# Cross-attention stack, layer 3: each head pair's pass in two units of four batches, groups of two batches

### What is the reference?

```python
def _cross_attention(q_in, kv_in, wq, bq, wk, bk, wv, bv, wo, bo, bias_k, bias_v):
    qh = (q_in @ wq + bq).reshape(b, q_len, H, K)          # H, K = 16, 128
    kh = (kv_in @ wk + bk).reshape(b, t, H, K)
    vh = (kv_in @ wv + bv).reshape(b, t, H, K)
    kh = jnp.concatenate([kh, jnp.broadcast_to(bias_k, (b, 1, H, K))], axis=1)
    vh = jnp.concatenate([vh, jnp.broadcast_to(bias_v, (b, 1, H, K))], axis=1)
    logits = jnp.einsum('bqhk,bthk->bhqt', qh, kh) / scale
    weights = jax.nn.softmax(logits, axis=-1)
    ctx = jnp.einsum('bhqt,bthk->bqhk', weights, vh).reshape(b, q_len, H * K)
    return ctx @ wo + bo

def _forward(...):
    x = x + _cross_attention(_layer_norm(x, ln1_scale, ln1_offset), xf_1, ...)
    x = x + _cross_attention(_layer_norm(x, ln2_scale, ln2_offset), xf_2, ...)
    h = _layer_norm(x, ln_mlp_scale, ln_mlp_offset)
    return x + gelu(h @ w_fc1 + b_fc1, approximate=False) @ w_fc2 + b_fc2
```

### Which lines change?

A pass is cut into two units of four batches. A unit has four groups of two batches: head 0, head 1, then the same for the other two batches. In each of its four slots a unit emits the scores of this group, the transpose of the group before, this group's probabilities, then a projection, the context of the group before, and another projection. The two projections of a slot are keys in slot 0, outputs of the unit before in slot 1, values in slot 2 and queries in slot 3. Probabilities get four buffers in place of three and their transposes three in place of two; a head has one bank for its context. The joins and the last MLP's list follow by half: the norm of half 0 stands beside the attention of half 1.

```diff
--- before.py
+++ after.py
@@ -21,7 +21,8 @@
 LN_EPS, LN2_EPS = 1e-5, 1e-6
 BIG = 2.0 ** 127
 LARGEST = 3.4e38
-EXPS = 3
+EXPS = 4
+PROBS = 3
 SLOTS = 6
 TURNED = 4
 VW = 32
@@ -30,7 +31,6 @@
 H3 = 16
 HG3 = 2
 T3 = P + 1
-GROUPS3 = [(0, 3), (3, 6), (6, 8)]
 
 
 STACK_1 = [("L1_xattn_q_b", 2), ("L1_xattn_k_b", 2), ("L1_xattn_fc_b", 8), ("L2_xattn_bq", 2), ("L2_xattn_bk", 2),
@@ -112,40 +112,71 @@
 HEADS_ATT = H3 // HG3
 PASSES = 2 * HEADS_ATT
 
-PASS = [("S3", 0, (0, 0)), ("q3", 0, (1, 0)), ("P3", 0, (0, 0)), ("T3", -1, (1, 2)), ("q3", 0, (1, 1)), ("PV3", -1, (1, 1)), ("W3", 1, 0), ("v3", 0, 1),
-        ("S3", 0, (0, 1)), ("v3", 0, 2), ("P3", 0, (0, 1)), ("T3", 0, (0, 0)), ("k3", 0, (1, 0)), ("PV3", -1, (1, 2)), ("v3", 0, 3),
-        ("S3", 0, (0, 2)), ("k3", 0, (1, 1)), ("P3", 0, (0, 2)), ("T3", 0, (0, 1)), ("W3", 1, 1), ("out3", -1, 0), ("PV3", 0, (0, 0)), ("W3", 1, 2),
-        ("out3", -1, 1),
-        ("S3", 0, (1, 0)), ("out3", -1, 2), ("P3", 0, (1, 0)), ("T3", 0, (0, 2)), ("out3", -1, 3), ("row3", 1, 0), ("PV3", 0, (0, 1)), ("WO3", 0, 0),
-        ("S3", 0, (1, 1)), ("k3", 1, (0, 0)), ("P3", 0, (1, 1)), ("T3", 0, (1, 0)), ("k3", 1, (0, 1)), ("PV3", 0, (0, 2)), ("q3", 1, (0, 0)),
-        ("S3", 0, (1, 2)), ("q3", 1, (0, 1)), ("P3", 0, (1, 2)), ("T3", 0, (1, 1)), ("PV3", 0, (1, 0)), ("v3", 1, 0)]
-
-
-def pass_order(p, early):
-
-    att, local = divmod(p, HEADS_ATT)
+UNITS = 2 * PASSES
+
+
+def groups_of(u):
+
+    p, half = divmod(u, 2)
+    return [(p, (hh, 2 * half + j)) for j in range(2) for hh in range(HG3)]
+
+
+def unit_order(u, without=()):
+
+    p, half = divmod(u, 2)
     order = []
-    for what, dp, i in PASS:
-        if dp == -1 and local == 0 or dp == 1 and p == PASSES - 1 or dp == 1 and local == HEADS_ATT - 1 and what == "q3":
-            continue
-        if (what, p + dp, i) not in early:
-            order.append((what, p + dp, i))
+
+    def put(what, at):
+        if at is not None and (what,) + at not in without:
+            order.append((what,) + at)
+
+    here, past = groups_of(u), groups_of(u - 1)[-1] if u else None
+    q, nh = divmod(u + 1, 2)
+    keys = [(q, (hh, nh)) if q < PASSES else None for hh in range(HG3)]
+    values = [(q, 2 * nh + e) if q < PASSES else None for e in range(2)]
+    outs = [((u - 1) // 2, 2 * ((u - 1) % 2) + e) if u else None for e in range(2)]
+    fillers = [[("k3", at) for at in keys], [("out3", at) for at in outs], [("v3", at) for at in values], [("q3", at) for at in keys]]
+    for n in range(4):
+        put("S3", here[n])
+        put("T3", here[n - 1] if n else past)
+        put("P3", here[n])
+        put(*fillers[n][0])
+        put("PV3", here[n - 1] if n else past)
+        put(*fillers[n][1])
+        if half == 0 and p + 1 < PASSES and n in (0, 2):
+            put("W3", (p + 1, 1 if n == 0 else 2))
+        if half == 1 and p + 1 < PASSES and n == 0:
+            put("W3", (p + 1, 0))
+            put("row3", (p + 1, 0))
+        if half == 0 and n == 1:
+            put("WO3", (p, 0))
     return order
 
 
 ATTEND2 = attention_order(2, {2: two("x2", 1), 4: [("q2", 1, 0)], 5: [("q2", 1, 1), ("bias", 1, 2)],
                               21: two("ctx2", 0), 22: [("o2", 0, 0)], 23: [("o2", 0, 1)], 24: [("n3", 0, 0), ("W3", 0, 1)], 25: [("y3", 0, 0)],
                               26: [("n4", 0, 0), ("W3", 0, 2)], 27: [("y4", 0, 0), ("W3", 0, 0)], 28: [("h3", 0, (0, 0)), ("h3", 0, (0, 1))],
-                              29: [("bias3", 0, 0), ("row3", 0, 0)], 32: [("k3", 0, (0, 0))], 33: [("k3", 0, (0, 1))], 34: [("q3", 0, (0, 0))],
-                              35: [("k3", 0, (1, 0))], 36: [("v3", 0, 0)]})
-JOIN_1 = (two("ctx2", 1) + [("v3", 0, 1), ("o2", 1, 0), ("o2", 1, 1), ("k3", 0, (1, 1)), ("n3", 1, 0), ("v3", 0, 2), ("y3", 1, 0), ("v3", 0, 3),
-          ("n4", 0, 1), ("q3", 0, (1, 0)), ("y4", 0, 1), ("h3", 0, (1, 0)), ("h3", 0, (1, 1)), ("q3", 0, (0, 1)), ("bias3", 0, 1)])
-EARLY_2 = [("k3", 8, (1, 0)), ("k3", 8, (1, 1)), ("v3", 8, 1), ("v3", 8, 2), ("v3", 8, 3), ("q3", 8, (0, 0)), ("q3", 8, (0, 1))]
-JOIN_2 = [("T3", 7, (1, 2)), ("k3", 8, (1, 0)), ("PV3", 7, (1, 1)), ("out3", 7, 0), ("out3", 7, 1), ("PV3", 7, (1, 2)), ("n4", 1, 0), ("v3", 8, 1),
-          ("out3", 7, 2), ("out3", 7, 3), ("y4", 1, 0), ("n4", 1, 1), ("v3", 8, 2), ("v3", 8, 3), ("h3", 1, (0, 0)), ("h3", 1, (0, 1)), ("y4", 1, 1),
-          ("k3", 8, (1, 1)), ("q3", 8, (0, 0)), ("h3", 1, (1, 0)), ("h3", 1, (1, 1)), ("q3", 8, (0, 1)), ("bias3", 1, 0), ("bias3", 1, 1)]
-JOIN_3 = [("PV3", 15, (1, 1)), ("out3", 15, 0), ("out3", 15, 1), ("T3", 15, (1, 2)), ("n4", 2, 0), ("PV3", 15, (1, 2)), ("out3", 15, 2), ("out3", 15, 3),
-          ("y4", 2, 0), ("h3", 2, (0, 0)), ("h3", 2, (0, 1)), ("n4", 2, 1), ("bias3", 2, 0)]
+                              29: [("bias3", 0, 0), ("row3", 0, 0)], 32: [("k3", 0, (0, 0))], 33: [("k3", 0, (1, 0))], 34: [("v3", 0, 0)],
+                              35: [("q3", 0, (0, 0))], 36: [("v3", 0, 1)]})
+JOIN_1 = (two("ctx2", 1) + [("q3", 0, (1, 0)), ("o2", 1, 0), ("o2", 1, 1), ("S3", 0, (0, 0)), ("n3", 1, 0), ("S3", 0, (1, 0)), ("P3", 0, (0, 0)),
+          ("k3", 0, (0, 1)), ("T3", 0, (0, 0)), ("P3", 0, (1, 0)), ("y3", 1, 0), ("k3", 0, (1, 1)), ("PV3", 0, (0, 0)), ("n4", 0, 1), ("W3", 1, 1),
+          ("S3", 0, (0, 1)), ("T3", 0, (1, 0)), ("P3", 0, (0, 1)), ("v3", 0, 2), ("PV3", 0, (1, 0)), ("S3", 0, (1, 1)), ("T3", 0, (0, 1)), ("y4", 0, 1),
+          ("P3", 0, (1, 1)), ("v3", 0, 3), ("W3", 1, 2), ("PV3", 0, (0, 1)), ("h3", 0, (1, 0)), ("k3", 1, (0, 0)), ("h3", 0, (1, 1)), ("bias3", 0, 1),
+          ("T3", 0, (1, 1)), ("k3", 1, (1, 0)), ("q3", 0, (0, 1)), ("PV3", 0, (1, 1)), ("q3", 0, (1, 1)), ("WO3", 0, 0)])
+JOIN_2 = [("S3", 7, (0, 2)), ("T3", 7, (1, 1)), ("P3", 7, (0, 2)), ("k3", 8, (0, 0)), ("PV3", 7, (1, 1)), ("k3", 8, (1, 0)), ("W3", 8, 0), ("row3", 8, 0),
+          ("S3", 7, (1, 2)), ("T3", 7, (0, 2)), ("P3", 7, (1, 2)), ("out3", 7, 0), ("PV3", 7, (0, 2)), ("out3", 7, 1), ("n4", 1, 0),
+          ("S3", 7, (0, 3)), ("T3", 7, (1, 2)), ("P3", 7, (0, 3)), ("v3", 8, 0), ("PV3", 7, (1, 2)), ("v3", 8, 1),
+          ("S3", 7, (1, 3)), ("T3", 7, (0, 3)), ("P3", 7, (1, 3)), ("y4", 1, 0), ("k3", 8, (0, 1)), ("PV3", 7, (0, 3)), ("k3", 8, (1, 1)), ("W3", 9, 1),
+          ("T3", 7, (1, 3)), ("v3", 8, 2), ("PV3", 7, (1, 3)), ("h3", 1, (0, 0)), ("h3", 1, (0, 1)), ("bias3", 1, 0), ("v3", 8, 3), ("W3", 9, 2),
+          ("q3", 8, (0, 0)), ("out3", 7, 2), ("S3", 8, (0, 0)), ("q3", 8, (1, 0)), ("out3", 7, 3), ("P3", 8, (0, 0)), ("n4", 1, 1),
+          ("S3", 8, (1, 0)), ("T3", 8, (0, 0)), ("P3", 8, (1, 0)), ("S3", 8, (0, 1)), ("PV3", 8, (0, 0)), ("T3", 8, (1, 0)), ("P3", 8, (0, 1)), ("y4", 1, 1),
+          ("S3", 8, (1, 1)), ("PV3", 8, (1, 0)), ("k3", 9, (0, 0)), ("T3", 8, (0, 1)), ("P3", 8, (1, 1)), ("row3", 9, 0), ("WO3", 8, 0),
+          ("h3", 1, (1, 0)), ("h3", 1, (1, 1)), ("bias3", 1, 1), ("k3", 9, (1, 0)), ("PV3", 8, (0, 1)), ("T3", 8, (1, 1)), ("q3", 8, (0, 1)), ("PV3", 8, (1, 1)),
+          ("q3", 8, (1, 1))]
+JOIN_3 = [("S3", 15, (0, 2)), ("T3", 15, (1, 1)), ("P3", 15, (0, 2)), ("k3", 15, (1, 1)), ("PV3", 15, (1, 1)), ("S3", 15, (0, 3)), ("T3", 15, (0, 2)),
+          ("P3", 15, (0, 3)), ("q3", 15, (1, 1)), ("out3", 15, 0), ("out3", 15, 1), ("n4", 2, 0), ("PV3", 15, (0, 2)), ("S3", 15, (1, 2)), ("T3", 15, (0, 3)),
+          ("P3", 15, (1, 2)), ("v3", 15, 3), ("S3", 15, (1, 3)), ("PV3", 15, (0, 3)), ("y4", 2, 0), ("T3", 15, (1, 2)), ("P3", 15, (1, 3)), ("PV3", 15, (1, 2)),
+          ("h3", 2, (0, 0)), ("h3", 2, (0, 1)), ("T3", 15, (1, 3)), ("PV3", 15, (1, 3)), ("bias3", 2, 0)]
 
 
 def last_mlp():
@@ -157,23 +188,32 @@
         if t >= 2:
             order.append(("down4", 0, t - 2))
         if t == 1:
+            order += [("out3", 15, 2), ("out3", 15, 3), ("n4", 2, 1)]
+        if t == 3:
             order += [("y4", 2, 1), ("bias3", 2, 1)]
-        if t == 3:
+        if t == 5:
             order += [("h3", 2, (1, 0)), ("h3", 2, (1, 1))]
         if t == MT + 1:
             order.append(("add4", 0, 0))
     return order + [("add4", 0, 1)]
 
 
-SPLIT3_AT = {9: 0, 10: 1, 11: 2, 12: 3}
+SPLIT3_AT = {19: 0, 21: 1, 23: 2, 25: 3}
+EARLY_1, EARLY_2, LATE_3 = set(ATTEND2 + JOIN_1), set(JOIN_2), set(JOIN_3)
 LAYER3 = []
-for p in range(PASSES):
-    LAYER3 += pass_order(p, set(ATTEND2 + JOIN_1) if p == 0 else EARLY_2 if p in (7, 8) else ())
-    if p in SPLIT3_AT:
-        LAYER3.append(("F3", 0, SPLIT3_AT[p]))
-    if p == HEADS_ATT - 1:
+for u in range(1, UNITS - 1):
+    if u == 2 * HEADS_ATT - 1:
         LAYER3 += JOIN_2
+    elif u != 2 * HEADS_ATT:
+        LAYER3 += unit_order(u, EARLY_1 if u < 3 else EARLY_2 if 2 * HEADS_ATT - 2 <= u < 2 * HEADS_ATT + 2 else LATE_3 if u == UNITS - 2 else ())
+    if u in SPLIT3_AT:
+        LAYER3.append(("F3", 0, SPLIT3_AT[u]))
 ORDER = FIRST + ATTEND1 + MLP_A + MLP_B + ATTEND2 + JOIN_1 + LAYER3 + JOIN_3 + last_mlp()
```

(93 more changed lines are left out.)

### What did one profiled run look like?

The page is one execution under the profiler, slowest core; times in us unless marked ns, Lnnn a source line. Parts: engine busy times, 40 slices in busy tenths (PEclk is TensorE's granted clock), DMA queues, the critical chain, the costliest instruction groups (busy, mean ns, idle before and its releaser), DMA issues.

```text
span 962.7 us, 17751 instructions
## 1 busy us (share of the span) xinstructions
PE 876.9 (91%) x6223; PEld 740.5 (77%) x6223; DVE 566.6 (59%) x1807; ACT 427.5 (44%) x1096; POOL 299.0 (31%) x344
## 2 busy tenths in 40 slices
PE   7898989989998785999999999878999999997798
PEld 5765677865555474899999999767999999997687
DVE  3576756545777754556555565564655565554464
ACT  3354732225765503554454444325455544543131
POOL 8145821106654602222212221232223322122110
PEclk9997979998998996999999999988999999999799
DMA  9300000010000100111011102301201210100001
GB/s 271 100 2 1 2 1 1 2 39 17 2 2 1 33 2 11 47 54 56 12 57 44 56 14 54 132 12 45 47 21 45 56 55 12 51 16 1 1 1 44
DMA packets 33573, 34.15 MB, mean 35 GB/s; under 512 B 3286, under 2 KB 32640, under 8 KB 33488
## 3 DMA queue, kind: packets, MB, share of 16 engines
q1 hardware_dynamic: 32144, 31.60, 11.0%
q0 software_dynamic: 1344, 1.44, 0.7%
HBM read 31.97 MB, written 1.05 MB: 34 GB/s over the span
## 4 chain that ended last, share of the span: by engine, by line
PE 68%; DVE 9%; issue 2%; ACT 2%; POOL 1%; DVEq 0%; ACTq 0%; POOLq 0%
PE bank L225 14%; PE bank L227 13%; PE bank L226 13%; PE bank L1375 6%; PE bank L1356 6%; PE bank L1271 3%; PE bank L1362 3%; PE bank L1281 2%; DVE E L834 2%; PE bank L1295 1%; PE bank L1301 1%; DVE stats L860 1%; PE bank L1404 1%; PE bank L1406 1%; PE bank L1405 1%
## 5 line engine op out<-in xcount | busy, mean ns | idle before, releaser
L663 POOL TENSOR_TENSOR E<-E,rs 128x384 f32<-128x384 f32 (+1 forms) x96 | 72.7, 757 | 364.1 <-DVE rs L1095 363.9
L771 ACT ACTIVATE E<-bank,nm 128x129 f32<-128x129 f32 x256 | 91.5, 365 | 189.0 <-DVE nm L1089 189.0
L615 POOL TENSOR_TENSOR E<-E,nm 128x512 f32<-128x512 f32 x96 | 97.8, 1042 | 86.6 <-DVE nm L834 86.5
L834 DVE CUSTOM_DVE_ANT_0 E<-bank,mask 128x128 f32<-128x128 f32 x384 | 84.9, 286 | 24.0 <-PE bank L1271 23.9
L225 PE MATMUL bank<-wo,ctxT 128*128 128x256 f32 x256 | 79.1, 309 | 5.9 <-DVE ctxT L1099 5.3
L735 ACT ACTIVATE E<-E 128x512 f32<-128x512 f32 x96 | 59.2, 630 | 49.2 <-POOL E L615 49.2
L1375 PE MATMUL bank<-PT,v 128*128 128x128 f32 x512 | 75.5, 282 | 1.6 <-ACT PT L672 1.6
L225 PE MATMUL bank<-w_v,cT 128*128 128x256 f32 x256 | 76.6, 299 | 0.3 <-issue 0.3
L1375 PEld LDWEIGHTS bank<-PT,v 128*128 128x128 f32 x512 | 70.7, 198 | 6.0 <-ACT PT L672 2.2
L1356 PE MATMUL bank<-kT,qT 128*128 128x129 f32 x512 | 75.1, 280 | 0.0
L227 PE MATMUL bank<-wo,ctxT 128*128 128x256 f32 x256 | 74.1, 289 | 0.0
(11 more groups left out here) (276 smaller groups left out, 2321.7 us busy)
## 6 DMA issues: line engine op xcount, KB each, us to landing
wst_q<-in_L_xattn_wq_dram SPq DMA_DIRECT2D x16, 256.0 KB, 3.0
wst_k<-in_L_xattn_wk_dram SPq DMA_DIRECT2D x16, 256.0 KB, 4.1
wst_v<-in_L_xattn_wv_dram SPq DMA_DIRECT2D x16, 256.0 KB, 4.3
wo_st<-in_L_xattn_wo_dram SPq DMA_DIRECT2D x16, 256.0 KB, 2.8
v_row<-in_L_xattn_bv_dram SPq DMA_DIRECT2D x16, 128.0 KB, 3.7
bias_v_row<-in_L_xattn_bias_v_dram SPq DMA_DIRECT2D x16, 128.0 KB, 4.3
oz<-in_ctx_dram SPq DMA_DIRECT2D x2, 512.0 KB, 9.1
x_all<-in_x_dram SPq DMA_DIRECT2D x2, 512.0 KB, 11.5
```

What stands on the lines that cost most here:

```text
L615: nc.gpsimd.tensor_tensor(E[:, t % SLOTS], E[:, t % SLOTS], nm[:, t % SLOTS, :, None].broadcast_to([P, 4, P]), ALU.subtract).then_inc(S["s ...
L663: nc.gpsimd.tensor_tensor(e, e, rs3[:, G % EXPS, 0:nb, None].broadcast_to([P, nb, P]), ALU.mult).then_inc(N["P_ready"], 1)
L771: last = nc.scalar.activation(E3[:, G % EXPS, b, :], Sb[G % 2][:, b * T3:(b + 1) * T3], ACT.Exp, scale=SCALE3, bias=nm3[:, G % EXPS, b:b + ...
L834: last = nc.vector.tensor_tensor_reduce(E[:, t % SLOTS, at], Sb[e][:, at * P:(at + 1) * P], masks[layer][:, h * NB + batch], -L["scale"], ...
```

### What were the times without the change?

| | |
|---|---|
| median of three runs | 965.36 us (962.67 to 965.52) |
| profiled execution | 964.48 us, span 962.7 us |
| PE busy | 876.9 us (91%) |
| DVE busy | 566.6 us (59%) |
| ACT busy | 427.5 us (44%) |
| POOL busy | 299.0 us (31%) |

### What happened to the run time?

The kernel now needs 9.5% more time.

The changed kernel took 1055.16 us, the median of four runs (1054.91 to 1057.18), where the kernel before took 964.01 us in the same comparison: a ratio of 1.0947, 95% interval 1.0931 to 1.0962. It is slower by 91 us.

A forecast was written before the change was run, and what follows sets the result against it. The prediction took TensorE to bound the kernel through layer 3, idle only at the joins. It summed -22 us (joins, clock included) + 8 us (heavy slots) + 3 us (group boundaries) = -11 us, giving 954 us, between 936 and 972.

The forecast's parts named there:

- TensorE as the limit in the steady part: Through layer 3: TensorE sets the time, busy 40.00 of 40.00 us in 560-600 us, idling only at the joins.
- The 3.9 us: Heavy steady slot: some 3.9 us of matmul, beside about 5 us of VectorE work and waiting.
- a group's own softmax chain: Groups beside a norm at the joins: maximum, two exps, reciprocal and GpSimd's product take about 2.7 us with handovers.
- VectorE's wait for the exps: Steady slots: VectorE waits about 0.9 us per group; about 0.5 us per heavy slot reaches TensorE, 8 us in all.
- its way to the other side: Every unit: VectorE is longer, 30 units lose 30 us, joins return 20: 975 us; slower by over 0.3% had chance 0.25.
- The joins: Layer 3's entry, middle and end: half of about 39 us idle and perhaps 8 us from low clock returns, -22 us.
- Group boundaries: Steady part: groups go from 96 to 128, and the additional boundaries cost 3 us.

### Why was the prediction wrong?

**The main cause.** The changed kernel takes 1055.16 us instead of 964.01 us because in nearly every slot the context matmul waits for ScalarE's copy of the turned probabilities of the group before, and ScalarE's list has this slot's exps ahead of that copy. The exps wait for this slot's scores and their maximum. In a light slot the chain from the start of the scores to the context matmul takes 2.6 us (503.76 to 506.36 us), where TensorE's own work, scores, transposes and one projection of about 1.45 us, ends after 2.2 us (at 505.99 us). Where VectorE has the low part of a weight block to make before the maximum (a weight split), the chain takes 3.3 us (517.23 to 520.56 us). The waits of TensorE's matmuls for this copy were 86.7 us in 118 waits. With the two steps exchanged in ScalarE's list alone, the kernel took 952.36 us: 103 us less, with the lists of all other engines as they were. With the context matmul set two groups behind instead (and values and outputs exchanging their slots), and ScalarE's order left, it took 974.27 us.

**What a group costs.** In 440-600 us the changed kernel did 132 context matmuls, four to a group, that is 33 groups, or 4.85 us a group. With the copy ahead of the exps in ScalarE's list it did 164, 41 groups, 3.90 us a group. The difference is 0.95 us a group; 103 us is 108 times that, of 128 groups in all, some of which lie in the joins. The same 160 us in the kernel before, the changed one and the one with the copy ahead (length, then busy us and instructions of TensorE's matmuls, its weight loads, VectorE, ScalarE and GpSimd, the granted clock, DMA share and GB/s):

```profile
440.00:600.00 160.00, 160.00 (x1147) 148.33 (x1146) 92.01 (x201) 78.68 (x252) 36.17 (x46) 1.00 0.15 44
440.00:600.00 160.00, 136.04 (x913) 118.77 (x913) 79.88 (x193) 63.95 (x209) 30.59 (x45) 1.00 0.11 34
440.00:600.00 160.00, 160.00 (x1141) 148.63 (x1139) 98.45 (x239) 84.36 (x263) 38.18 (x56) 1.00 0.14 44
```

**Why the kernel before did not pay for it.** It too had exps ahead of the copy on ScalarE. But its pass emits the transposes of one group and then the context of the one before that, and in five of six slots two projections stand between the scores and the context. The copy had a slot to be late in, and in 440-600 us no wait of TensorE for it is listed. The change moved the context one group nearer and left one projection of the two, and so took that room away. With the one group's distance given back alone the changed kernel became 81 us shorter (974.27 us), and with the second projection alone 52 us (1003.48 us, a single run).

**TensorE as the limit in the steady part: the step that failed.** The prediction took the full TensorE of the kernel before (40.00 of 40.00 us) as a property of layer 3 and costed the new slots as matmul time of 3.9 us plus what VectorE's excess adds. It followed a group's own softmax chain from its maximum to GpSimd's product, put it at 2.7 us, and stopped. It never followed the turned probabilities onward to the context matmul in the next slot, nor asked what stands before their copy in ScalarE's list. That dependence closes a loop of one slot: scores, maximum, exps, copy, context, projection, next scores. Of this the sum had nothing; it was 0.95 us a group. The 3.9 us themselves were right for a slot without the wait (3.90 us).

**VectorE's wait for the exps: 8 us foreseen, no price seen.** The prediction had VectorE wait about 0.9 us a group for the exps, as the reciprocal follows the scaled maximum directly. The wait is real, 28.9 us in 33 waits in 440-600 us (the kernel before already had 15.3 us in 20), but it was read as the danger, and so was its way to the other side, VectorE the longer engine and 975 us. With the reciprocal moved behind an eviction that wait fell to 8.0 us and the kernel took 1058.23 us, no less. With the copy ahead of the exps, the same move left the time at 953.03 beside 952.36 us. VectorE was 50% busy in 440-600 us (79.88 of 160 us); it was part of the loop by what it does between the scores and the exps (an eviction, at times a split of 0.69 us, the maximum), not by its total. The figure of 975 us was 80 us short of what happened.

**The joins: right in kind, about half of the size.** The prediction let half of the idle time of the three joins come back, -22 us with the clock. It can be read from the run with the copy ahead. In three windows at the entry, the middle and the end of layer 3 (345-400, 600-720 and the 89 us before the last microsecond) TensorE's idle time falls from 13.6, 13.6 and 16.2 us before to 8.7, 10.9 and 11.8 us: from 43.5 to 31.5 us, or 12 us, while the kernel gains 11.6 us. The granted clock rises from 0.84 to 0.91 at the entry, is 0.94 in both in the middle, and 0.90 and 0.92 at the end. What that gave back was not separated: over the whole span TensorE is busy for 876.9 us before and 876.8 us with the copy ahead, so whatever the clock gave back there was taken by other costs, of which more groups are one. What the halves still wait for are their own softmax chains, as the waits of TensorE of that run with the copy ahead show, the transposes (L1398) waiting for GpSimd's product:

```profile
PE bank L1398 <- POOL E L703: 13.4, 13, 3.8
...
PE bank L269 <- DVE hT L1098: 4.5, 2, 2.5
```

In the kernel before, the wait for the normed input (hT) was 12.6 us in four waits, and that for GpSimd's product 11.5 us in six.

**Group boundaries: small, as foreseen.** The prediction gave 3 us to the greater number of groups. Between 440 and 600 us, where TensorE shows no wait in either, the kernel before has 1147 matmuls and the one with the copy ahead 1141, 0.5% fewer. Over the 400 us or so of steady attention that is 2 us, an estimate from one window.

**The number.** The forecast of 954 us lies beside the 952.36 us of the kernel with the copy ahead, but by terms that missed in both directions (about 12 us of gain, not 22, and about 2 us of cost, not 11). That it lies there is luck, and says nothing for the forecast, which was about the kernel as it stood.

The Trainium skill, in "Trainium Kernel Development and Optimization", section "Performance Expectations", says that matmul busy time is a bad metric of how near a kernel is to its roofline, because matmuls are pipelined. This case's trace agrees: in 440-600 us of the changed kernel, busy time fell by 15% (160.00 to 136.04 us) while the matmuls fell by 20% (1147 to 913), and TensorE's weight loads by 20% (148.33 to 118.77 us).

### What carries over to other kernels?

When a change puts two dependent steps nearer in a shared list, walk the list of each engine between them, not only TensorE's: an instruction with its input ready can stand behind one whose input is made in the same slot, and that closes a loop whose length is the slot's. A steady part without a single wait does not show how much slack it has, so look for how many groups lie between producer and consumer before moving either. Where engines walk one common list, exchanging two neighbouring steps for one engine alone can be worth more than the whole change around it.

### What was not expected of the hardware?

A wait of TensorE shows only in part on its matmul row. In 440-600 us of the changed kernel that row has 24.0 us of waits for the copy, and the weight-load row has 34.3 us for the same 33 waits:

```profile
PEld bank L1407 <- ACT PT L708: 34.3, 33, 1.5
```

The slowdown was nearer to the second: 33 groups at 0.95 us each are 31 us. It was so in the other kernels too. With the context two groups behind, 46 matmuls were missing against the kernel with the copy ahead, 6.4 us at 0.14 us each (160 us over 1141 matmuls), where the matmul row lists 2.8 us and the weight-load row 7.3 us. With both projections ahead of the context, 90 were missing, 12.6 us, where the rows list 8.9 and 13.6 us.
